# Two layers on one core: in the second layer, a pair's down products one step behind its up products instead of two, with a ring of two activated pairs instead of four

## The chip, the cores and the metric

The kernel runs on one core of a Trainium2 chip. The metric is the device time of one execution in microseconds (us); less is better. Three runs of the kernel before are at hand, and a profile of one execution.

## The reference

`x` is (2, 1024, 256), with a conditioning vector of 256 for each of the two batch entries.

```
# layer 0: a two-product block whose matrices carry a rank-8 part made from the condition
c   = layernorm(cond) * gamma + beta
w   = gelu(c @ W1 + b1) @ W2 + b2            -> a1, b1, a2, b2 per batch entry
mid = gelu(x @ base_down + (x @ a2) @ b2.T)
x   = x + (x + mid @ base_up.T + (b1 * mid summed) @ a1.T)
# layer 1: a mixture of 4 experts (2 chosen per batch entry), and one shared expert
gate = softmax(logits from means over thirds of x, scaled and shifted by the condition)
out  = sum over the top 2 experts e: w_e * mask_e * (gelu(x @ ew1[e] + eb1[e]) @ ew2[e] + eb2[e])
x    = x + out + (gelu(x @ sw1 + sb1) @ sw2 + sb2)      # hidden size 1024
```

## The kernel before

**Products.** All work runs on transposed data: 128 partitions of channels, 512 tokens wide. A float32 product is made from three single-pass products: each operand is rounded to a high part (`_hi`), and what is left is its low part (`_lo`). `product` (L771) issues low weight by high data, high by high, high weight by low data. Every one is a weight load (PEld) and a matrix product (PE) of 128 x 512.

**Visits, steps, pairs.** Layer 1 has 12 visits: the shared expert over four blocks of 512 tokens, then for each batch entry and each of its two chosen experts two blocks. The hidden 1024 channels are 8 tiles of 128, taken as 4 pairs. A visit is thus 4 steps, and there are STEPS = 48 steps `g`, step g being pair g % 4 of visit g // 4.

- `expert_up(g)` (L940) computes two hidden tiles of a pair: 2 tiles x 2 input tiles x 3 = 12 products into two of the four PSUM banks `up_ps`.
- ScalarE, `gelu_ring(g)` (L377), reads each tile twice: gelu into `h_hi` (rounded, L385) and into `act_out` (full, L386).
- VectorE (L738) subtracts: `h_lo = act_out - h_hi`, one operation for the pair, and raises `s_split`.
- `expert_down(g)` (L956) waits for `s_split` and adds the pair's 12 products onto the visit's two output tiles in `down_ps` (tile 0 and tile 1; two sets of banks, used by turns).
- After a visit's fourth pair VectorE adds the two output tiles to `x` (`result`, L688), scaled by the expert's weight over each third of the tokens.

`h_hi` and `h_lo` are rings of RING pairs: gelu(g) and h_lo(g) may write only when down(g - RING) is done.

**The order.** Each engine works off its own list in the order in which it is written; semaphores tie the lists together. TensorE's list for layer 1 is the loop at L992: in step g it issues up(g), then down(g - LAG). With LAG = 2 it begins up(0), up(1), up(2), down(0), up(3), down(1), and ends up(47), down(45), and then the last four parts in an order of their own, L998 to L1002: tile 0 of down(46), tile 0 of down(47), tile 1 of down(46), and `last_halves`, which computes tile 1 of down(47) as two halves of 256 tokens in a bank of their own.

**Beside the loop.** Weights of the next expert are loaded by SP into `landing` (a load is let go by the low part of the unit before), rounded by ScalarE (`weight_hi`, L408) and VectorE (`weight_lo`, L542) at step `split_at(unit, q)` (L184), which depends on LAG for units 2 to 4. In the first steps VectorE also does the routing: at step 0 the aggregates; behind the down products of TensorE's step 2 stands a small product for the gate (L1008); VectorE then makes the logits (`route_logits`, L614 to L623), ScalarE loads another table, takes the exponent (L445) and loads the first table again, and at steps 3 to 5 VectorE picks the experts and makes their weights and biases.

**The tail.** `last_result` (L710) adds the last visit's four pieces to `x`, and SP stores tile 0 (256 KB) and the two halves of tile 1 (128 KB each).

Of the kernel before, what the change touches and what calls it, by code (L numbers as in the profile page):

```python
# [10 lines left out]
KT = D // P  # L11
# [9 lines left out]
N = 512  # L21
# [8 lines left out]
VISITS = [(0, blk) for blk in range(BLOCKS)] + [  # L30
    (1 + b * TOPK + s, b * HALVES + h) for b in range(B) for s in range(TOPK) for h in range(HALVES)]
STEPS = len(VISITS) * PAIRS
LAG = 2
RING = 4
MID_TILES = BLOCKS * KT
MID_PAIRS = BLOCKS

# [28 lines left out]
def build(nc, xT, small, w1, aux, w2, base, experts, out):  # L66
# [7 lines left out]
    with ctx:  # L74
        def sb(name, shape, dt=fp32, stack=ctx):
            return stack.enter_context(nc.sbuf_tensor(name, shape, dt))

        def pb(name, shape):
            return ctx.enter_context(nc.psum_tensor(name, shape, fp32))

        def sem(name):
            return ctx.enter_context(nc.semaphore(name))
# [74 lines left out]
        wb_lo = sb("wb_lo", [P, PAIRS, PIECE], f32r)  # L157
        h_hi = sb("h_hi", [P, RING, 2, N], f32r)
        h_lo = sb("h_lo", [P, RING, 2, N], f32r)

# [5 lines left out]
        down_ps = pb("down_ps", [P, 2 * KT, N])  # L166
# [54 lines left out]
        s_dn = sem("down_pair_done")  # L221
# [20 lines left out]
        def wset(unit, q):  # L242
            hi, lo = sets[unit % 2]
            return hi[:, q, :], lo[:, q, :]


        def free_after(unit, q):
            return max(i for i, (u, _) in enumerate(VISITS) if u == unit - 2) * PAIRS + q


        def split_at(unit, q):
            return 7 + q if unit == 1 else free_after(unit, q) + LAG + 1

# [75 lines left out]
        def _(act):  # L329
# [47 lines left out]
            def gelu_ring(g, bias):  # L377
                pair = MID_PAIRS + g
                act.wait_ge(s_split, pair - 1)
                if g >= RING:  # L380
                    act.wait_ge(s_dn, g - RING + 1)
                for j in range(2):
                    act.wait_ge(s_up, 2 * pair + j + 1)
                    src = up_ps[:, 2 * (pair % 2) + j, :]
                    a.activation(h_hi[:, g % RING, j, :], src, ACT.Gelu_apprx_tanh, **bias(j))  # L385
                    a.activation(act_out[:, pair % 2, j, :], src, ACT.Gelu_apprx_tanh,  # L386
# [66 lines left out]
        def _(dve):  # L453
# [3 lines left out]
            def step(ins):  # L457
                done[0] += 1
                ins.then_inc(s_dve, 1)
                dve.wait_ge(s_dve, done[0])  # L460
# [227 lines left out]
            def result(n):  # L688
                unit, blk = VISITS[n]
                b, h = divmod(blk, HALVES)  # L690
                for dt in range(KT):
                    if dt == 0:
                        dve.wait_ge(s_first, n + 1)
                    else:
                        dve.wait_ge(s_dn, (n + 1) * PAIRS)
                    for third, lo, hi in PARTS[h]:
                        src = down_ps[:, (n % 2) * KT + dt, lo:hi]
                        dst = x[:, blk, dt, lo:hi]
                        if unit == 0:
                            last = v.scalar_tensor_tensor(  # L700
                                dst, src, out_bias[:, b, third, dt:dt + 1], dst, ALU.add, ALU.add)
                        else:
                            last = v.scalar_tensor_tensor(
                                dst, src, third_w[:, unit - 1, third:third + 1], dst, ALU.mult,
                                ALU.add)
                    last.then_inc(s_evac, 1)
# [3 lines left out]
            def last_result():  # L710
                n = len(VISITS) - 1
                unit, blk = VISITS[n]
                b, h = divmod(blk, HALVES)

                def add(dt, psum, at, lo, hi):
                    for third, first, end in PARTS[h]:
                        p, q = max(lo, first), min(hi, end)
                        if p < q:
                            last = v.scalar_tensor_tensor(  # L719
                                x[:, blk, dt, p:q], psum[:, at + p - lo:at + q - lo],  # L720
                                third_w[:, unit - 1, third:third + 1], x[:, blk, dt, p:q],
                                ALU.mult, ALU.add)
                    return last

                dve.wait_ge(s_first, n + 1)
                add(0, down_ps[:, (n % 2) * KT, :], 0, 0, N).then_inc(s_evac, 1)
                dve.wait_ge(s_dn, STEPS - 1)
                step(add(1, down_ps[:, (n % 2) * KT + 1, :], 0, 0, N))
                dve.wait_ge(s_tail, 1)
                add(1, LAST_PS[0], 0, 0, N // 2).then_inc(s_evac, 1)  # L730
                dve.wait_ge(s_dn, STEPS)
                add(1, LAST_PS[1], 0, N // 2, N).then_inc(s_evac, 1)

            for g in range(STEPS):
                if g >= RING:
                    dve.wait_ge(s_dn, g - RING + 1)
# [21 lines left out]
                for n in range(len(VISITS)):  # L758
                    if g == max(n * PAIRS + PAIRS - 1 + LAG, 6):
                        result(n)  # L760
                for u in range(1, UNITS):
                    for q in range(PAIRS):
                        if g == split_at(u, q):
                            weight_lo(u, q)
            last_result()

        @block.tensor
        def _(pe):
            mm = nc.tensor.matmul

            def product(dst, w_hi, w_lo, v_hi, v_lo, start, stop):  # L771
                mm(dst, w_lo, v_hi, start=start, stop=False)  # L772
                mm(dst, w_hi, v_hi, start=False, stop=False)  # L773
                return mm(dst, w_hi, v_lo, start=False, stop=stop)  # L774
# [165 lines left out]
            def expert_up(g):  # L940
                n, q = divmod(g, PAIRS)
                unit, blk = VISITS[n]
                hi, lo = wset(unit, q)
                if g < BLOCKS * PAIRS and q == 0:
                    pe.wait_ge(s_xlo, blk + 1)
                pe.wait_ge(s_wlo, unit * PAIRS + q + 1)
                for j in range(2):
                    tile = MID_TILES + 2 * g + j
                    pe.wait_ge(s_gelu, tile - 3)
                    for k in range(KT):  # L950
                        at = (k * 2 + j) * P
                        last = product(up_ps[:, tile % 4, :], hi[:, at:at + P], lo[:, at:at + P],
                                       x_hi[:, blk, k, :], x_lo[:, blk, k, :], k == 0, k == KT - 1)
                    last.then_inc(s_up, 1)

            def expert_down(g, parts=range(KT)):  # L956
                n, q = divmod(g, PAIRS)
                unit, _ = VISITS[n]
                hi, lo = wset(unit, q)
                pe.wait_ge(s_split, MID_PAIRS + g + 1)  # L960
                ends = PAIRS - 1
                for dt in parts:
                    tile = MID_TILES + n * KT + dt
                    if n == len(VISITS) - 1 and dt == 1:
                        ends = PAIRS - 2
                    if q == 0:
                        pe.wait_ge(s_evac, tile - 3)
                    for j in range(2):
                        at = KT * 2 * P + j * D + dt * P
                        last = product(down_ps[:, tile % 4, :], hi[:, at:at + P], lo[:, at:at + P],  # L970
                                       h_hi[:, g % RING, j, :], h_lo[:, g % RING, j, :],
                                       q == 0 and j == 0, q == ends and j == 1)
                    if dt == 0 and q == PAIRS - 1:
                        last.then_inc(s_first, 1)
                if KT - 1 in parts:
                    last.then_inc(s_dn, 1)
# [14 lines left out]

            for g in range(STEPS + LAG):  # L992
                if g < STEPS:
                    expert_up(g)
                if g == PAIRS + LAG:
                    pe.wait_ge(s_shift, 1)

                if g == STEPS + LAG - 2:  # L998
                    expert_down(STEPS - 2, [0])
                    expert_down(STEPS - 1, [0])  # L1000
                    expert_down(STEPS - 2, [1])
                    last_halves()  # L1002
                elif LAG <= g < STEPS + LAG - 2:
                    expert_down(g - LAG)
                if g == 2:
                    pe.wait_ge(s_gprod, 1)
                    pe.wait_ge(s_evac, MID_TILES)
                    mm(down_ps[:, 2, 0:B * 3 * E], ones[:, :], to_sum[:, :], start=True,  # L1008
                       stop=True).then_inc(s_gate, 1)
# [69 lines left out]
```

## Time and profile before

| | us |
|---|---|
| median of 3 runs | 314.52 |
| lowest to highest | 314.24 to 314.68 |
| the profiled execution's own time | 314.2 |
| its span, first to last instruction | 312.4 |
| TensorE busy in the span | 307.1 |
| VectorE busy | 141.1 |
| ScalarE busy | 171.7 |
| mean granted TensorE clock, share of full speed | 0.999 |

A profile comes from one execution, the median from three; the span is 1.8 us shorter than the execution's own time, which has what lies before the first and behind the last instruction. TensorE's products are pipelined: one lasts 0.39 us in the records while the next starts 0.23 us after it, so the starts and not the durations tell the rate.

### The profile page before, as it was taken

The page shows a single profiled execution, that of the slowest core. Times are in us where ns is not written, and L with a number is a line of the kernel's source. Part 1 is how long each engine was busy: PE and PEld are TensorE (multiplying, and loading weights), DVE is VectorE, ACT ScalarE, POOL GpSimd, SP SyncE. Part 2 cuts the span into 40 slices and gives each one's busy share as a digit, 9 for nine tenths or more (in the row PEclk, how much of TensorE's full clock was granted, in tenths as well). Part 3 has the DMA queues.
Part 4 walks back from the last instruction along what each step waited for, and adds up shares of the span by engine and source line. Part 5 has one row for each costly group of instructions (what it writes and reads, how often), then busy time and mean ns, then how long its engine had stood idle before and what let it go on. Part 6 is the DMA issues. An engine that isn't in the chain of part 4 may idle for free.

```text
span 312.4 us, 3935 instructions
## 1 busy us (share of the span) xinstructions
PE 307.1 (98%) x1536; PEld 252.1 (81%) x1536; DVE 141.1 (45%) x227; ACT 171.7 (55%) x287; POOL 1.4 (0%) x22
## 2 busy tenths in 40 slices
PE   7999999999999999999999999999999999999996
PEld 7676788888888888888888888888888888888885
DVE  2377698757455415346141554143371332412333
ACT  3557699754657453675536665454755445353530
POOL 1000000000000000000000000000000000000000
PEclk9999999999999999999999999999999999999999
DMA  7999500005222300032200224010010000000101
GB/s 278 405 430 414 237 3 0 0 2 184 85 69 76 125 0 2 17 117 68 69 1 0 69 68 134 0 69 0 0 69 0 0 0 3 0 0 0 69 0 67
DMA packets 6802, 24.46 MB, mean 78 GB/s; under 512 B 760, under 2 KB 1016, under 8 KB 5888
## 3 DMA queue, kind: packets, MB, share of 16 engines
q1 hardware_dynamic: 6624, 23.92, 20.8%
q10 hardware_dynamic: 160, 0.30, 0.3%
q8 instruction: 12, 0.20, 0.3%
q14 instruction: 6, 0.05, 0.1%
HBM read 22.12 MB, written 2.10 MB: 78 GB/s over the span
## 4 chain that ended last, share of the span: by engine, by line
PE 86%; DMA 6%; SPq 4%; DVE 2%; issue 1%; DVEq 0%
PE down_ps L772 15%; PE down_ps L773 15%; PE down_ps L774 15%; PE up_ps L774 14%; PE up_ps L772 14%; PE up_ps L773 14%; DMA w1s<-base 6%; SPq L259 2%; SPq L262 1%; DVE x L719 1%; DVE eff L516 0%; DVE eff_lo L522 0%; SPq L273 0%; DVE eff_hi L520 0%; SPq L275 0%
## 5 line engine op out<-in xcount | busy, mean ns | idle before, releaser
L738 DVE TENSOR_TENSOR h_lo<-act_out,h_hi 128x1024 fp32r<-128x1024 f32 x48 | 58.8, 1225 | 146.2 <-ACT act_out L386 146.2
L385 ACT ACTIVATE h_hi<-up_ps,bias_sel 128x512 fp32r<-128x512 f32 x64 | 44.1, 689 | 81.6 <-PE up_ps L774 81.2
L773 PE MATMUL down_ps<-h_hi,wa_hi 128*128 128x512 f32 (+1 forms) x130 | 50.2, 386 | 0.0
L772 PE MATMUL down_ps<-h_hi,wa_lo 128*128 128x512 f32 (+1 forms) x130 | 50.2, 386 | 0.0
L774 PE MATMUL down_ps<-h_lo,wa_hi 128*128 128x512 f32 (+1 forms) x130 | 50.2, 386 | 0.0
L772 PE MATMUL up_ps<-x_hi,wa_lo 128*128 128x512 f32 x128 | 49.9, 390 | 0.0
L774 PE MATMUL up_ps<-x_lo,wa_hi 128*128 128x512 f32 x128 | 49.9, 390 | 0.0
L773 PE MATMUL up_ps<-x_hi,wa_hi 128*128 128x512 f32 x128 | 49.8, 389 | 0.0
L386 ACT ACTIVATE act_out<-up_ps,bias_sel 128x512 f32<-128x512 f32 x64 | 43.6, 682 | 0.0
L385 ACT ACTIVATE h_hi<-up_ps,par 128x512 fp32r<-128x512 f32 x32 | 22.0, 688 | 30.1 <-PE up_ps L774 29.8
L772 PEld LDWEIGHTS down_ps<-h_hi,wa_lo 128*128 128x128 f32 x130 | 24.4, 188 | 5.0
L773 PEld LDWEIGHTS down_ps<-h_hi,wa_hi 128*128 128x128 f32 x130 | 24.4, 188 | 5.0
L774 PEld LDWEIGHTS down_ps<-h_lo,wa_hi 128*128 128x128 f32 x130 | 24.4, 188 | 4.9
L773 PEld LDWEIGHTS up_ps<-x_hi,wa_hi 128*128 128x128 f32 x128 | 24.1, 188 | 5.0
L772 PEld LDWEIGHTS up_ps<-x_hi,wa_lo 128*128 128x128 f32 x128 | 24.0, 188 | 5.0
L774 PEld LDWEIGHTS up_ps<-x_lo,wa_hi 128*128 128x128 f32 x128 | 24.0, 188 | 4.9
L772 PE MATMUL up_ps<-x_hi,wb_lo 128*128 128x512 f32 x64 | 24.9, 389 | 0.0
L774 PE MATMUL up_ps<-x_lo,wb_hi 128*128 128x512 f32 x64 | 24.9, 389 | 0.0
L773 PE MATMUL down_ps<-h_hi,wb_hi 128*128 128x512 f32 x64 | 24.9, 389 | 0.0
L773 PE MATMUL up_ps<-x_hi,wb_hi 128*128 128x512 f32 x64 | 24.9, 389 | 0.0
L772 PE MATMUL down_ps<-h_hi,wb_lo 128*128 128x512 f32 x64 | 24.9, 389 | 0.0
L774 PE MATMUL down_ps<-h_lo,wb_hi 128*128 128x512 f32 x64 | 24.9, 389 | 0.0
(144 smaller groups left out, 336.6 us busy)
## 6 DMA issues: line engine op xcount, KB each, us to landing
landing<-experts SPq DMA_DIRECT2D x20, 512.0 KB, 4.2
w<-w SPq DMA_DIRECT2D x7, 1024.0 KB, 16.3
yT<-x SPq DMA_DIRECT2D x7, 256.0 KB, 2.0
x<-xT SPq DMA_DIRECT2D x3, 512.0 KB, 17.0
w<-w SPq DMA_DIRECT2D x2, 512.0 KB, 11.4
x<-xT SPq DMA_DIRECT2D x2, 256.0 KB, 12.0
par<-small SPq DMA_DIRECT2D x1, 313.0 KB, 4.1
w1s<-w ACTq DMA_DIRECT2D x1, 256.0 KB, 4.3
```

Source lines behind the costliest of these rows:

```text
L259: sp.dma_start(w2s[stage][:, c, :], w2[stage, c, :, :]).then_inc(s_w2[stage][c], 16)
L262: sp.dma_start(x[:, blk, :, :], xT[:, blk, :, :]).then_inc(s_x[blk], 16)
L385: a.activation(h_hi[:, g % RING, j, :], src, ACT.Gelu_apprx_tanh, **bias(j))
L386: a.activation(act_out[:, pair % 2, j, :], src, ACT.Gelu_apprx_tanh, **bias(j)).then_inc(s_gelu, 1)
L719: last = v.scalar_tensor_tensor(x[:, blk, dt, p:q], psum[:, at + p - lo:at + q - lo], third_w[:, unit - 1, third:third + 1], x[:, blk, dt, ...
L738: v.tensor_tensor(h_lo[:, g % RING, :, :], act_out[:, g % 2, :, :], h_hi[:, g % RING, :, :].bitcast(fp32), ALU.subtract).then_inc(s_split, 1)
L772: mm(dst, w_lo, v_hi, start=start, stop=False)
L773: mm(dst, w_hi, v_hi, start=False, stop=False)
L774: return mm(dst, w_hi, v_lo, start=False, stop=stop)
```

## The change

LAG goes from 2 to 1 and RING from 4 to 2. TensorE's list becomes up(0), up(1), down(0), up(2), down(1), and so on, to up(47), down(46), tile 0 of down(47), `last_halves`: the special order of the last two pairs is left out, as down(46) is now issued whole in step 47. VectorE's `last_result` takes the sums in the order in which they now come: first tile 1 of pairs 44 to 46, then tile 0, then the two halves.

Through LAG, `split_at` for units 2 to 4, the step of `result` and the step of TensorE's wait for the logits move one step earlier each; through RING the waits of `gelu_ring` and of VectorE's loop become `s_dn >= g - 1`.

```diff
-LAG = 2
-RING = 4
+LAG = 1
+RING = 2
...
+                dve.wait_ge(s_dn, STEPS - 1)
+                step(add(1, down_ps[:, (n % 2) * KT + 1, :], 0, 0, N))
                 dve.wait_ge(s_first, n + 1)
                 add(0, down_ps[:, (n % 2) * KT, :], 0, 0, N).then_inc(s_evac, 1)
-                dve.wait_ge(s_dn, STEPS - 1)
-                step(add(1, down_ps[:, (n % 2) * KT + 1, :], 0, 0, N))
                 dve.wait_ge(s_tail, 1)
...
                 if g == PAIRS + LAG:
                     pe.wait_ge(s_shift, 1)
-
-                if g == STEPS + LAG - 2:
-                    expert_down(STEPS - 2, [0])
+                if g == STEPS + LAG - 1:
                     expert_down(STEPS - 1, [0])
-                    expert_down(STEPS - 2, [1])
                     last_halves()
-                elif LAG <= g < STEPS + LAG - 2:
+                elif LAG <= g:
                     expert_down(g - LAG)
```

## Rows read from the trace of the kernel before

**Rows 1.** The page: busy time, share and count; the chain that ended last.

```profile
PE 307.1 (98%) x1536; PEld 252.1 (81%) x1536; DVE 141.1 (45%) x227; ACT 171.7 (55%) x287; POOL 1.4 (0%) x22
...
PE 86%; DMA 6%; SPq 4%; DVE 2%; issue 1%; DVEq 0%
```

**Rows 2.** Stretches: from:to, length, busy us of each engine (instructions), clock, DMA share, GB/s.

```profile
48.02:64.57 16.55, 16.55 (x75) 13.74 (x74) 11.46 (x24) 14.23 (x27) 0.00 (x0) 1.00 0.00 1
...
70.00:307.00 237.00, 237.00 (x1047) 196.32 (x1046) 92.97 (x126) 124.17 (x188) 0.00 (x0) 1.00 0.13 43
```

**Rows 3.** Instructions by time (start, us, what), TensorE: first products of up(1), up(2), down(0).

```profile
50.74 0.39 PE L772 MATMUL up_ps<-x_hi,wa_lo 128*128 128x512 f32 x1
...
53.46 0.39 PE L772 MATMUL up_ps<-x_hi,wa_lo 128*128 128x512 f32 x1
...
56.18 0.39 PE L772 MATMUL down_ps<-h_hi,wa_lo 128*128 128x512 f32 x1
```

**Rows 4.** Instructions by time, VectorE: h_lo(0).

```profile
52.41 1.23 DVE L738 TENSOR_TENSOR h_lo<-act_out,h_hi 128x1024 fp32r<-128x1024 f32 x1 [1.20 <-ACT act_out L386]
```

**Rows 5.** Instructions by time, TensorE: down(45)'s first product; first and last half-width product.

```profile
301.23 0.39 PE L772 MATMUL down_ps<-h_hi,wa_lo 128*128 128x512 f32 x1
...
308.03 0.28 PE L772 MATMUL down_ps<-h_hi,wa_lo 128*128 128x256 f32 x1
...
309.34 0.28 PE L774 MATMUL down_ps<-h_lo,wa_hi 128*128 128x256 f32 x1
```

**Rows 6.** Instructions by time, VectorE, the end; then its last add by shape (busy, mean ns).

```profile
302.80 1.22 DVE L738 TENSOR_TENSOR h_lo<-act_out,h_hi 128x1024 fp32r<-128x1024 f32 x1 [4.21 <-ACT act_out L386]
306.87 0.88 DVE L719 SCALAR_TENSOR_TENSOR x<-down_ps,third_w,x 128x170 f32<-128x170 f32 x2 [2.85 <-PE down_ps L774]
...
309.14 1.00 DVE L719 SCALAR_TENSOR_TENSOR x<-down_ps,third_w,x 128x170 f32<-128x170 f32 x3
...
L719 DVE SCALAR_TENSOR_TENSOR x<-down_ps,third_w,x 128x256 f32<-128x256 f32 x1 | 0.5, 474 | 0.0
```

**Rows 7.** Instructions by time: a down product of layer 0 behind a late wait.

```profile
37.83 0.43 DVE L522 TENSOR_TENSOR eff_lo<-eff,eff_hi 128x256 fp32r<-128x256 f32 x1
...
38.31 0.18 PEld L772 LDWEIGHTS down_ps<-mid_hi,eff_lo 128*128 128x128 f32 x1 [0.50 <-DVE eff_lo L522]
38.31 0.50 PE L772 MATMUL down_ps<-mid_hi,eff_lo 128*128 128x512 f32 x1
...
38.65 0.40 PE L773 MATMUL down_ps<-mid_hi,eff_hi 128*128 128x512 f32 x1
```

**Rows 8.** Instructions by time, VectorE: a step with h_lo, result and a weight.

```profile
96.08 1.22 DVE L738 TENSOR_TENSOR h_lo<-act_out,h_hi 128x1024 fp32r<-128x1024 f32 x1 [3.08 <-ACT act_out L386]
97.22 1.65 DVE L700 SCALAR_TENSOR_TENSOR x<-down_ps,out_bias,x 128x170 f32<-128x170 f32 x4
98.79 1.22 DVE L542 TENSOR_TENSOR wb_lo<-landing,wb_hi 128x1024 fp32r<-128x1024 f32 x1
```

**Rows 9.** Instructions by time: the routing's detour, gate product to h_lo(3).

```profile
58.90 0.29 PE L1008 MATMUL down_ps<-to_sum,ones 128*128 128x24 f32 x2
...
59.35 0.39 PE L773 MATMUL up_ps<-x_hi,wa_hi 128*128 128x512 f32 x1
...
60.65 0.21 ACT L445 ACTIVATE probs<-z 128x8 f32<-128x8 f32 x1 [1.71 <-DVE z L623]
...
64.63 1.23 DVE L738 TENSOR_TENSOR h_lo<-act_out,h_hi 128x1024 fp32r<-128x1024 f32 x1 [2.88 <-ACT act_out L386]
```

**Rows 10.** SP's issues by time; then stretches as in rows 2.

```profile
307.77 0.33 SPq L308 DMA_DIRECT2D yT<-x  x1
309.78 0.81 SPq L304 DMA_DIRECT2D yT<-x  x2
...
308.60:309.40 0.80, 0.80 (x9) 0.80 (x7) 0.77 (x3) 0.00 (x0) 0.00 (x0) 1.00 0.85 328
...
310.50:311.60 1.10, 0.00 (x0) 0.00 (x0) 0.00 (x0) 0.00 (x0) 0.00 (x0) 1.00 0.68 238
```

## The prediction

> **What bounds the kernel now.** I read the page's busy times first: the reader is to see that TensorE is busy for 98% of the span, and that the chain of work that ended last lies on TensorE for 86% of it, with a few per cent of DMA before layer 0 [rows 1]. That does not yet say that layer 1 has no gap, so I cut the span into stretches [rows 2]. In the first, from layer 1's first up product (48.02 us) into the routing, and in the second, 237 us of steady loop, TensorE's busy time equals the stretch to the last digit at a granted clock of 1.00 (the level of 2.4 GHz). In the second VectorE is busy 92.97 us and ScalarE 124.17 us of 237.00: both idle about half of it. So in layer 1 time is set by the number of products alone. The change leaves every product in place. It can gain nothing there; it can only lose, by opening a gap. The whole question is how much cover each down product has left.
>
> **The unit.** up(1) starts at 50.74 and up(2) at 53.46 [rows 3]: 12 products take 2.72 us, 0.227 us each. I call this U. up(0) starts one U before 50.74, at 48.02. down(0) starts at 56.18, after up(0), up(1), up(2).
>
> **What the change moves.** No operation is added or removed on any engine and no DMA is; the order of TensorE's list changes. Before, down(g) follows up(g+2). After, it follows up(g+1). What must fit under the cover is the path from up(g)'s end to the end of h_lo(g): two activations of the second tile on ScalarE, then the subtraction on VectorE.
>
> In the steady loop I take this path from the last pair: up(47) ends and the next product starts at 301.23 [rows 5]; h_lo(47) starts at 302.80 and takes 1.22, so it ends at 304.02 [rows 6]. That is 2.79 us after up(47). To this I add the restart of TensorE behind a wait that ends late. One such wait stands in layer 0 [rows 7]: eff_lo ends at 38.26, the weight load and the product behind it start together at 38.31, and the next product starts at 38.65, 0.34 later where the loop's pitch is 0.23. The restart costs 0.05 + 0.11 = 0.16 us. The path is 2.95 us.
>
> Middle of the loop: after the change down(g-2) and up(g), that is 2U = 5.44 us, lie between up(g-1) and down(g-1). 5.44 - 2.95 leaves 2.49 us free in every step. Before, four U (10.88 us) lay between, and 7.93 were free. Cost nothing. Were the cover gone, each of the 46 steps in the middle would cost what it lacks.
>
> The ring of two does not bind either. gelu(g) must wait for down(g-2), which is now issued ahead of up(g) itself: whoever has up(g)'s result has that already. The same holds for h_lo(g). The expert weights' rounding moves one step earlier with LAG (units 2 to 4; unit 1 stays at steps 7 to 10), and the down product that frees the slot moves with it, so its two instructions stand in the same place against TensorE. A step with everything on VectorE has h_lo, the result and a weight's low part: 1.22 + 1.65 + 1.22 = 4.09 us [rows 8], under 5.44. SP's queue: the expert loads are started by the weights' low parts (units 2 to 4 by those of steps 7 on) and stay at least one visit early; the stores of results stand behind them in the same order. GpSimd has no work there.
>
> **The two ends of the loop** are different: there only one U lies between, not two.
>
> Start. down(0) now follows up(0) and up(1) and could start at 53.46 [rows 3]. Its h_lo starts at 52.41 and takes 1.23, so it ends at 53.64 [rows 4]. That is 2.90 after up(0)'s end, 0.11 later than in the loop, as ScalarE comes to gelu(0) from the last rounding of x; nothing of that moves. 53.64 + 0.16 = 53.80: TensorE waits 0.34 us.
>
> End. up(47), down(46), then down(47): one U is 2.72, the path 2.95. TensorE waits 0.23 us. Before, down(45) and half of down(46) lay between, so nothing showed.
>
> Sum: 0.34 + 0.23 = **0.57 us**.
>
> **The routing** is the one place where ScalarE leaves its work: after gelu(2) it loads a table, waits for the logits, takes the exponent and loads the table back. Times before [rows 9]: gate product 58.90, exponent 60.65, h_lo(3) 64.63 to 65.86. So h_lo(3) ends 6.96 us after the gate product. After the change that product stands behind down(1), one U later in the list: 48.02 + 5U + 0.34 = 61.96. h_lo(3) ends at 68.92, restart included 69.08. From the gate product down(3) is 0.22 (the product itself: the second product of up(3) starts at 59.35, where without it up(3) would start at 58.90 and its second product at 59.13) plus up(3), down(2), up(4) = 8.16 later: 70.34. It is free by 1.26 us: half the normal slack, but no stall. Later routing steps are VectorE's alone: h_lo(4) can wait until the 2.49 us of slack are used up, and what stands ahead of it is done in the time between two h_lo, 5.44 less 1.22. Cost nothing; bounds 0 and, if routing took 1.3 us more, a first visible loss.
>
> **The tail.** The last twelve products are of half width: they start at 308.03, and the last one, at 309.34, takes 0.28 and ends at 309.62 [rows 5]. VectorE's last three adds take 1.00 from 309.14 to 310.14, the very last 0.47 of it [rows 6], so that one started at 309.67, both 0.05 after the last product and right behind its neighbour: the two engines were equal. After, VectorE adds the sum of pairs 0 to 2 (output tile 1) while TensorE waits for h_lo(47). Then let F be the end of down(47)'s part for tile 0: it lies 0.16 after the half-width products begin (a product of 0.39 at a pitch of 0.23), so the last one ends at F + 1.43. VectorE has from F the two adds of 0.88 [rows 6], less 0.08 of overlap with the next (starts of 96.08 and 97.22 are 1.14 apart for 1.22, [rows 8]), and two short ones of 0.53: with 0.04 for waking, its last add can start at F + 1.37. TensorE is the later, by little, and the end follows it as before: nothing gained, nothing lost. What moves closer is the store of tile 0, of 256 KB. It was issued at 307.77 and sent between 308.6 and 309.4 (0.8 us at 328 GB/s), the last two were issued from 309.78 on and sent from 310.5 [rows 10]. After, it is issued at F + 0.96, 0.04 behind its adds, and the very last at F + 2.00: 1.04 apart, against 0.8 of sending. Bounds: 0, as these do not meet, and 0.4 if the store between them (128 KB, half as long) pushes the last one back. I take 0.
>
> **Restart, bounds.** Below: 0, if the wait's release hides in TensorE's queue; then the two waits are 53.64 - 53.46 = 0.18 and 2.79 - 2.72 = 0.07, together 0.25 us. Above: a full weight load (0.18) in series in place of 0.11, and 0.05 plus 0.05 for further waking [rows 7], 0.17 more at each end: 0.57 + 0.34 = 0.91. I take the row's 0.16 since that wait is of the same kind (VectorE's result, a down product behind it).
>
> **A rule against the change.** The clock: in the stretches of [rows 2] it is granted 1.00, and the wait of [rows 7], with 0.50 us without a weight load, was followed by products at the 0.23 pitch, so it did not fall there and the sum stays 0.57. Did it fall for one step (2U) to the lower level of 1.2 GHz, where that step takes twice as long, the sum would be 0.57 + 5.44 = 6.0 us. For this the Trainium skill, TensorE: Matmul & The Clock Gate, section "A second HAM failure mode: psum-queue depth-cycling", tells of a kernel whose engine paused briefly between groups of products, so often that its clock went down and up; the sum by it is the 6.0, by the rows the 0.57. The change makes two pauses, each no longer than that of [rows 7], so I go by the rows.
>
> **From sum to time.** The profiled execution took 314.2 us for a span of 312.4; the median of the three runs is 314.52, 0.3 above. On the median: 314.52 + 0.57 = **315.1 us**, +0.18%. A difference of 0.2%, 0.63 us, is about what a measurement of this kernel can tell from none, so my sum sits just under it.
>
> **Rivals.**
> (a) Forecast: both ends stall, 0.45 to 0.7 us in all: 315.0 to 315.2. Chance 0.52, one third of it over 0.63.
> (b) Slower: the restart at the two ends costs more than the layer 0 row shows, as the wait stops the queue of products and the weight loads drawn ahead. It decides from 0.03 more per restart on, 0.19 in place of 0.16 (0.63 in all); price up to 0.91, plus up to 0.4 at the last store: 315.2 to 315.8. For: the row is one sample. Against: it was the same kind of wait. Chance 0.20.
> (c) The waits hide: half or more of each is not there, 314.5 to 314.9. For: the stalls are differences of 0.2 us between numbers of 3. Chance 0.16.
> (d) The middle stalls: the routing takes 1.3 us more than now, or a step lacks cover. 0.1 us a step over 46 steps would give 314.52 + 0.57 + 4.6 = 319.7; a routing longer by 2.3 us, one of stall, 316.1. Against: 2.49 and 1.26 us of slack. Chance 0.05.
> (e) The clock falls for a step after a pause: 6.0 more, about 320.5. For it speaks nothing in the rows; against it [rows 7]. Chance 0.04.
> (f) Smaller rings move the tiles in memory and something runs otherwise by tenths of a us, either way: 0.03.
>
> Within 0.2%: 0.35 + 0.03 + 0.13 + 0.01 = 0.52. Slower: 0.17 + 0.17 + 0.05 + 0.04 + 0.01 = 0.44. Faster by over 0.2%: 0.04 (from c and f); nothing on the path is shortened. Range: (c)'s lower end to (b)'s upper end, 314.5 to 315.9; (d), (e) stay out. The forecast's own range is 315.0 to 315.2.
>
> **What would show it.** In the changed trace, TensorE idle 0.34 us before down(0) and 0.23 before down(47), both released by VectorE's h_lo; none between; h_lo(3) about 1.4 us ahead of down(3); the last add 0.5 us after the last product. Wrong: a gap per step, a granted clock under 1.00, or a last store that lands later against the last add than now.

## The result and the profile after

| | before | after |
|---|---|---|
| median of 20 runs, us | 314.33 | 315.07 |
| lowest to highest | 314.08 to 314.68 | 314.73 to 315.47 |
| profiled execution, us | 314.2 | 314.86 |
| its span, us | 312.4 | 313.1 |

The ratio is 1.0023, 95% interval 1.0017 to 1.0029: 0.72 us slower, with 0.53 to 0.91 for the interval. The forecast was 0.57 (315.1 on the median of three runs). It is a small loss. The ratio lies just beyond the 0.2% that I had set as the bound, and its interval reaches down to 1.0017, so on which side of that bound the loss lies is not settled.

The page of the changed kernel: busy time of each engine, then the chain that ended last.

```profile
PE 308.0 (98%) x1536; PEld 252.1 (81%) x1536; DVE 141.0 (45%) x227; ACT 172.0 (55%) x287; POOL 1.4 (0%) x22
...
PE 82%; DMA 6%; DVE 5%; SPq 3%; ACT 1%; issue 1%; DVEq 0%
```

The counts are those of before [rows 1], and the work per engine is too. The chain has lost 4 points of TensorE and won 3 of VectorE: at the start of layer 1 it now crosses over to VectorE, where TensorE waits for h_lo. This says that there is such a place, not what it costs; a chain that leaves TensorE once may stay with other engines for a while, though TensorE is busy all that time.

Next the instructions of the changed kernel by time, at the start of layer 1 (start, us, what; in brackets the idle time before and who ended it). TensorE, its weight loads, and VectorE:

```profile
48.02 0.39 PE L772 MATMUL up_ps<-x_hi,wa_lo 128*128 128x512 f32 x1
...
53.23 0.39 PE L774 MATMUL up_ps<-x_lo,wa_hi 128*128 128x512 f32 x1
53.70 0.50 PE L772 MATMUL down_ps<-h_hi,wa_lo 128*128 128x512 f32 x1
54.04 0.39 PE L773 MATMUL down_ps<-h_hi,wa_hi 128*128 128x512 f32 x1
...
56.56 0.39 PE L772 MATMUL up_ps<-x_hi,wa_lo 128*128 128x512 f32 x1
```

```profile
53.70 0.19 PEld L772 LDWEIGHTS down_ps<-h_hi,wa_lo 128*128 128x128 f32 x1 [0.50 <-DVE h_lo L738]
```

```profile
52.42 1.23 DVE L738 TENSOR_TENSOR h_lo<-act_out,h_hi 128x1024 fp32r<-128x1024 f32 x1 [1.22 <-ACT act_out L386]
```

Layer 1 begins at the same 48.02, and h_lo(0) is as late as before [rows 4]. It ends at 53.65; down(0) starts at 53.70 and its second product at 54.04, 0.34 later. up(2) starts at 56.56. Without a gap it would have started at 53.46 + 2.72 = 56.18, so this place costs 0.38 us. The products' rows hardly show the gap: by its record the one before lasts to 53.62, and the 0.50 us of down(0)'s first take in another part of it. The starts and the idle time of the weight load do show it.

The same at the end of the loop, TensorE, then VectorE, then SP's stores; last, stretches of the kernel before (the first) and of the changed one (columns as in rows 2, DMA share and GB/s at the end):

```profile
304.33 0.39 PE L772 MATMUL down_ps<-h_hi,wa_lo 128*128 128x512 f32 x1
...
306.83 0.39 PE L774 MATMUL down_ps<-h_lo,wa_hi 128*128 128x512 f32 x1
307.19 0.50 PE L772 MATMUL down_ps<-h_hi,wa_lo 128*128 128x512 f32 x1
307.52 0.40 PE L773 MATMUL down_ps<-h_hi,wa_hi 128*128 128x512 f32 x1
...
308.68 0.28 PE L772 MATMUL down_ps<-h_hi,wa_lo 128*128 128x256 f32 x1
...
310.00 0.28 PE L774 MATMUL down_ps<-h_lo,wa_hi 128*128 128x256 f32 x1
```

```profile
305.91 1.23 DVE L738 TENSOR_TENSOR h_lo<-act_out,h_hi 128x1024 fp32r<-128x1024 f32 x1 [4.21 <-ACT act_out L386]
307.25 0.87 DVE L719 SCALAR_TENSOR_TENSOR x<-down_ps,third_w,x 128x170 f32<-128x170 f32 x2
308.95 1.85 DVE L719 SCALAR_TENSOR_TENSOR x<-down_ps,third_w,x 128x170 f32<-128x170 f32 x5 [0.82 <-PE down_ps L774]
```

```profile
309.85 0.33 SPq L308 DMA_DIRECT2D yT<-x  x1
310.37 0.84 SPq L304 DMA_DIRECT2D yT<-x  x2
```

```profile
309.40:310.50 1.10, 0.22 (x2) 0.02 (x1) 0.74 (x3) 0.00 (x0) 0.00 (x0) 1.00 0.00 0
...
310.60:311.30 0.70, 0.00 (x0) 0.00 (x0) 0.20 (x1) 0.00 (x0) 0.00 (x0) 1.00 0.88 345
311.30:312.30 1.00, 0.00 (x0) 0.00 (x0) 0.00 (x0) 0.00 (x0) 0.00 (x0) 1.00 0.81 283
```

down(46) starts at 304.33 (up(47) has ended), h_lo(47) ends at 307.14, 2.81 later, and tile 0 of down(47) starts at 307.19. The half-width products start at 308.68. From 306.83 they would have started 7 pitches of 0.227 later (a pitch is the time from one product's start to the next one's), at 308.42: 0.26 us. From behind the first place to the last product, the second place included, the windows say (columns as in rows 2):

```profile
53.90:310.00 256.10, 256.10 (x1136) 212.03 (x1135) 105.42 (x159) 135.65 (x205) 0.00 (x0) 1.00 0.12 40
```

TensorE's busy time fills the stretch. By this row alone the gap at 307 would be overlooked: a product lasts 0.39 to 0.50 in the records at a pitch of 0.23, so a pause of 0.26 drowns in it. The rows of the kernel before that fill their stretch in the same way [rows 2] could therefore not rule out a gap of this size either; its products' starts do, as no two in layer 1 are further apart than usual but for the 0.08 us around the gate product. I therefore count from start to start, over the whole of layer 1: first up product to last product takes 309.34 - 48.02 = 261.32 before [rows 5] and 310.00 - 48.02 = 261.98 after. That is 0.66 us, and 0.38 + 0.26 = 0.64 of it stand at the two places. The last add ends at 310.80, 0.66 later than before [rows 6], and the span ends 2.27 behind it (2.28 before): the stores cost nothing more, though they are now sent with no pause between them, where before nothing was sent from 309.4 to 310.5. I call this length of layer 1 (first start to last start) L below. It comes from one profiled execution, and is free of what layer 0 and the stores do from run to run; the kernel before and the three below that have no gap agree on it within 0.01 us.

### The profile page after: what moved, and what is told of

Read it like the earlier page. It is cut to its first block, busy times and chain, and to the rows that moved or that the text cites. A ratio compares the mean times of both kernels' runs of the same rounds, so it can differ in the third digit from the quotient of the medians.

```text
span 313.1 us, 3937 instructions
## 1 busy us (share of the span) xinstructions
PE 308.0 (98%) x1536; PEld 252.1 (81%) x1536; DVE 141.0 (45%) x227; ACT 172.0 (55%) x287; POOL 1.4 (0%) x22
## 4 chain that ended last, share of the span: by engine, by line
PE 82%; DMA 6%; DVE 5%; SPq 3%; ACT 1%; issue 1%; DVEq 0%
PE down_ps L772 14%; PE down_ps L773 14%; PE down_ps L774 14%; PE up_ps L773 13%; PE up_ps L772 13%; PE up_ps L774 13%; DMA w1s<-base 6%; SPq L259 2%; DVE x L554 1%; SPq L262 1%; DVE wa_lo L542 1%; DVE x L719 1%; DVE eff L516 1%; DVE eff_lo L522 1%; DVE mid_lo L547 1%
```

## The experiments

All of them change the changed kernel or the kernel before by a few lines. Each was timed against the kernel before on the same chip (314.32 to 314.34 us in all three sets of runs).

**Cover the start alone.**

```diff
+                elif g == 2:
+                    expert_down(0)
+                    expert_down(1)
-                elif LAG <= g:
+                elif 2 < g:
                     expert_down(g - LAG)
```

> TensorE's list begins up(0), up(1), up(2), down(0), down(1) and then goes on with a lag of one; the ring stays at two and the end is that of the changed kernel. Theory of the two ends: the 0.38 us wait ahead of down(0) is gone and the 0.26 ahead of down(47) stays, so the time is 0.25 to 0.35 us over the kernel before and 0.3 to 0.45 under the changed one. Rival, the loss lies in the ring or in the smaller tiles' places in memory: the time stays at the changed kernel's, 0.7 over the kernel before. h_lo(3) should come some 0.5 to 0.7 us ahead of down(3), as gelu(2) now has to wait for down(0) behind up(2).

Measured: 314.51 us, ratio 1.0008 (0.9999 to 1.0017), 0.17 over the kernel before by the medians, 0.26 by L (261.58). The interval of the ratio just takes in no difference at all, so it is L that shows the loss. By the medians I had expected 0.25 to 0.35 over the kernel before and 0.3 to 0.45 under the changed one; it is 0.17 over and 0.56 under, while L, at 0.26 and 0.40, is as expected. The gap ahead of down(0) is gone, that ahead of down(47) is there (306.37 to 306.73 from start to start). h_lo(3) ends at 69.43, 0.53 ahead of down(3) at 69.96. The ring of two is still in place, and it is not what costs.

**Cover the end alone.**

```diff
-RING = 2
+RING = 4
...
-                if g == STEPS + LAG - 1:
+                if g == STEPS - 1:
+                    expert_down(STEPS - 3)
+                    expert_down(STEPS - 2, [0])
                     expert_down(STEPS - 1, [0])
+                    expert_down(STEPS - 2, [1])
                     last_halves()
-                elif LAG <= g:
+                elif LAG <= g < STEPS - 2:
                     expert_down(g - LAG)
```

VectorE's `last_result`, left out here, is in the order of the kernel before again.

> The lag stays one in the loop, but the end of TensorE's list is that of the kernel before (up(46), up(47), down(45), tile 0 of down(46), tile 0 of down(47), tile 1 of down(46), two halves), for which the ring has four pairs. Theory of the two ends: only the 0.38 us ahead of down(0) stays, so 0.35 to 0.45 us over the kernel before. Rival, the ring or memory: all of the loss is gone, as the ring is four again.

Measured: 314.67 us, ratio 1.0011 (1.0002 to 1.0020), 0.33 over the kernel before (a little under the expected 0.35 to 0.45), 0.42 by L (261.74). The ring is four again and the start's loss is there all the same, so the ring is not its cause. The two losses add up: 0.26 + 0.42 = 0.68 against 0.66.

**Cover both.** The two edits together, ring of four, lag of one in between.

> Both ends covered, the lag of one in the 44 steps between, ring of four. Theory of the two ends: the time of the kernel before within 0.1 us, and TensorE without a gap from the first up product of layer 1 to the last product. Rival, each step of lag one costs something too small for a record (0.01 us or so a step): 0.3 to 0.5 us remain.

Measured: 314.36 us, ratio 1.0001 (0.9992 to 1.0010). TensorE's first up product of layer 1 and its last product:

```profile
48.08 0.39 PE L772 MATMUL up_ps<-x_hi,wa_lo 128*128 128x512 f32 x1
...
309.40 0.28 PE L774 MATMUL down_ps<-h_lo,wa_hi 128*128 128x256 f32 x1
```

L is 309.40 - 48.08 = 261.32, that of the kernel before to the last digit. 44 steps of lag one cost nothing measurable.

**Make h_lo come sooner instead.** The order, lag and ring of the changed kernel stay.

```diff
+                if g in (0, STEPS - 1):
+                    dve.wait_ge(s_gelu, 2 * (MID_PAIRS + g) + 1)
+                    v.tensor_tensor(h_lo[:, g % RING, 0, :], act_out[:, g % 2, 0, :],
+                                    h_hi[:, g % RING, 0, :].bitcast(fp32), ALU.subtract)
+                    dve.wait_ge(s_gelu, 2 * (MID_PAIRS + g) + 2)
+                    v.tensor_tensor(h_lo[:, g % RING, 1, :], act_out[:, g % 2, 1, :],
+                                    h_hi[:, g % RING, 1, :].bitcast(fp32),
+                                    ALU.subtract).then_inc(s_split, 1)
+                else:
...
```

Behind `else` stands the one operation as it was.

> The changed kernel, ring of two and lag of one, but for pairs 0 and 47 VectorE takes h_lo in two operations, the first as soon as the first tile's activation is there. That makes the path from the up products to the down products 0.5 us shorter at both ends, more than either wait. Theory that the waits are late h_lo: the time of the kernel before within 0.1 us (0.7 us under the changed one). Rival, a cost of the order itself (a product behind a wait that is barely in time still pays a restart of 0.1 to 0.2): 0.2 to 0.4 us over the kernel before.

Measured: 314.33 us, ratio 1.0002 (0.9993 to 1.0011), L 261.33. Instructions by time of this kernel, VectorE and then TensorE at the start:

```profile
51.21 0.69 DVE L739 TENSOR_TENSOR h_lo<-act_out,h_hi 128x512 fp32r<-128x512 f32 x1
52.37 0.69 DVE L742 TENSOR_TENSOR h_lo<-act_out,h_hi 128x512 fp32r<-128x512 f32 x1 [0.46 <-ACT act_out L386]
```

```profile
53.13 0.39 PE L783 MATMUL up_ps<-x_lo,wa_hi 128*128 128x512 f32 x1
53.36 0.39 PE L781 MATMUL down_ps<-h_hi,wa_lo 128*128 128x512 f32 x1
```

h_lo(0) is complete at 53.06, 0.30 ahead of the place of down(0) at 53.36, and the product follows at the ordinary pitch of 0.23. Its weight load starts at 53.14, 0.08 behind h_lo's end and 0.22 ahead of the product; in the changed kernel, behind the wait, load and product both start at 53.70. So the order by itself is free, and so are the ring of two, the smaller tiles and the new order of `last_result`, which all stay here; what costs is h_lo ending behind its product's place, and being in time by 0.3 us is enough to pay no restart (the time from h_lo's end until products flow again, less their ordinary pitch). This is the changed kernel without its loss; no kernel here is faster than the one before.

**The ring alone.** `RING = 2` in the kernel before, lag two.

> The kernel before with the ring of two pairs alone; the lag stays two. Now gelu(g) waits for down(g-2), which TensorE issues behind up(g), so ScalarE starts one unit (2.72 us) later in each step; the path from there to h_lo takes about 4 us and 8.2 us of products cover it. Theory of the two ends: no gap, the time of the kernel before within 0.1 us. Rival, the ring costs: a gap per step or the 0.7 us of the changed kernel.

Measured: 317.95 us (316.98 to 318.97), ratio 1.0110 (1.0090 to 1.0131), 3.6 us slower. My expectation failed. The median stands between two groups: three executions took 316.98, 317.28 and 317.36 us at a mean granted clock of 1.000, and three took 318.55, 318.82 and 318.97 us at 0.995. The profile is of one of the second group (318.55). TensorE and ScalarE by time, then windows of the end:

```profile
303.70 0.39 PE L774 MATMUL down_ps<-h_lo,wa_hi 128*128 128x512 f32 x1
...
305.06 0.39 PE L774 MATMUL down_ps<-h_lo,wa_hi 128*128 128x512 f32 x1
307.99 0.79 PE L772 MATMUL down_ps<-h_hi,wa_lo 128*128 128x512 f32 x1 [2.53 <-DVE h_lo L738]
308.58 0.63 PE L773 MATMUL down_ps<-h_hi,wa_hi 128*128 128x512 f32 x1
```

```profile
300.47 0.70 ACT L386 ACTIVATE act_out<-up_ps,bias_sel 128x512 f32<-128x512 f32 x1
304.18 0.69 ACT L385 ACTIVATE h_hi<-up_ps,bias_sel 128x512 fp32r<-128x512 f32 x1 [3.02 <-issue]
```

```profile
290.00:305.00 15.00, 15.00 (x68) 12.43 (x67) 5.25 (x7) 5.95 (x11) 0.00 (x0) 1.00 0.10 36
...
308.00:311.20 3.20, 3.20 (x8) 2.52 (x9) 0.25 (x1) 0.00 (x0) 0.00 (x0) 0.50 0.00 0
311.40:313.90 2.50, 2.50 (x17) 2.14 (x16) 1.72 (x5) 0.00 (x0) 0.00 (x0) 1.00 0.27 105
```

There is one gap, ahead of down(47). With a lag of two and a ring of two gelu(47) waits for down(45), which stands behind up(47): down(45)'s last product runs from 303.70 to 304.09, ScalarE starts at 304.18, and h_lo(47) at 306.71 in place of 302.80 [rows 6]. In the middle 8.2 us of products cover that, as I had worked out; but at the end only down(45) and half of down(46) are left, and I had not looked there. The pause is 2.93 - 0.23 = 2.70 us. L grew by 4.37, so 1.67 are left. They are in the products of the second window, where the granted clock is 0.50, the level of 1.2 GHz, and the products of 512 columns start 0.43 us apart. Some 0.14 of it would be there at full clock too (0.11 at the first product and 0.03 in those behind it, as in the changed kernel), so the lower clock costs about 1.53 us. The two groups agree: their medians are 1.54 apart (318.82 and 317.28), and the group at 1.000 is 2.94 over the kernel before, where pause and restart are 2.84.

**Three pairs in the ring.** `RING = 3` in the kernel before, lag two.

> The kernel before (lag two, its own end) with a ring of three pairs. The ring of two under a lag of two made TensorE wait once, 2.7 us ahead of down(47), as gelu(47) there waits for down(45), which stands behind up(47). With three pairs gelu(47) waits for down(44), which stands ahead of up(47). Theory that a lag of L wants a ring of L + 1: the time of the kernel before within 0.1 us and no gap. Rival, any ring under four shows at the end: 0.3 us or more over it.

Measured: 314.33 us, ratio 1.0001 (0.9992 to 1.0010), L 261.33. So a ring of one pair more than the lag was enough here, two for a lag of one and three for a lag of two, and at a lag of two one pair less cost the time above. A ring of one at a lag of one was not run.

**How much cover the middle has.** Two or three operations of VectorE on a tile of their own (`extra`, which nothing reads) ahead of h_lo in six steps (19, 27, 35, 38, 42, 46) of the changed kernel; the diff is that of two, the other has `range(3)`.

```diff
+        extra = sb("extra", [P, 3, KT, N])
...
                 dve.wait_ge(s_gelu, 2 * (MID_PAIRS + g) + 2)
+                if g in (19, 27, 35, 38, 42, 46):
+                    for i in range(2):
+                        v.tensor_tensor(extra[:, i, :, :], x[:, 0, :, :], x[:, 0, :, :],
+                                        ALU.subtract)
```

> The changed kernel with two more operations of VectorE (each as long as h_lo, on tiles that nothing reads) ahead of h_lo in six steps of the middle: h_lo comes 2.28 us later there. Slack as predicted, 2.49 us: no gap, the time of the changed kernel within 0.2 us. Rival, the middle has less cover than said: up to 2.3 us x 6 more.

Measured: 315.01 us, ratio 1.0019 (1.0010 to 1.0028), L 261.96 against the 261.98 of the changed kernel: 2.28 us of delay in each of six steps cost nothing.

> The same with three operations, 3.42 us. Slack of 2.45 us (2.49 less 0.04, the restart being 0.20): a wait of 0.97 us in each of the six steps, 5.8 us in all, so about 320.9. Rival, the clock falls behind pauses of about 1 us: twice 2.72 us or more on top at each, 330 or more, and a granted clock under 0.99.

Measured: 320.56 us, ratio 1.0201 (1.0187 to 1.0216). VectorE and then TensorE by time at the first of the six, and windows around it:

```profile
153.64 3.50 DVE L742 TENSOR_TENSOR extra<-x 128x1024 f32<-128x1024 f32 x3 [4.06 <-ACT act_out L388]
157.05 1.22 DVE L744 TENSOR_TENSOR h_lo<-act_out,h_hi 128x1024 fp32r<-128x1024 f32 x1
```

```profile
157.28 0.39 PE L780 MATMUL up_ps<-x_lo,wb_hi 128*128 128x512 f32 x1
158.33 0.50 PE L778 MATMUL down_ps<-h_hi,wb_lo 128*128 128x512 f32 x1 [0.66 <-DVE h_lo L744]
158.66 0.39 PE L779 MATMUL down_ps<-h_hi,wb_hi 128*128 128x512 f32 x1
```

```profile
156.00:158.30 2.30, 1.67 (x8) 1.05 (x6) 2.27 (x3) 1.86 (x4) 0.00 (x0) 1.00 0.00 0
158.40:164.00 5.60, 5.60 (x25) 4.62 (x26) 2.89 (x5) 1.74 (x3) 0.00 (x0) 1.00 0.00 1
```

h_lo comes 157.05 - 153.64 = 3.41 us later. From 157.28 to 158.66 there are 1.38 us where two pitches would be 0.45: a gap of 0.93 with its restart, the same in all six. So the middle's cover is 3.41 - 0.93 = 2.48 us, and the two kernels bracket it from both sides. L grew by 5.47 over the changed kernel's: six gaps of 0.93 and some 0.03 each in the products behind make 5.76, and the 0.26 ahead of down(47) is gone, since the wait in step 46 now stands ahead of down(46) and gives h_lo(47) the time. That leaves 5.50.

## Why the prediction was right, and where it was short

**The time and the sum.** The changed kernel took 315.07 us where 315.1 was forecast, but that closeness is in part luck: the forecast stood on a median of three runs, 314.52, and the twenty runs of the same kernel gave 314.33. From there the sum of 0.57 leads to 314.90. What was forecast is the difference, and it is 0.72 by the ratio and 0.66 by L, a little beyond my own 0.45 to 0.7 by the one and inside it by the other.

**What bounds it; nothing to gain.** Right. The same work, TensorE without a gap in the middle, no saving anywhere; with both ends covered the lag of one takes exactly the old length.

**Middle of the loop, 2.49 us free.** Right, and the best-tested step: no loss at 2.28 us of delay, 0.93 at 3.41, which gives 2.48.

**The ring of two does not bind.** Right for a lag of one (shown with the ring of two kept and the loss gone, and with a ring of four and the loss there). The reason given, that down(g-2) is issued ahead of up(g), is what the ring of two under a lag of two lacks.

**Start, 0.34 us.** The place and the releaser were right; it measured 0.38. **End, 0.23 us.** Measured 0.26. The term that was mis-sized is the restart: I took 0.16 from the one row of layer 0 [rows 7]. In the changed kernel it is 0.05 to the restart, 0.11 at the first product, and 0.03 more in the products behind it (the eleven from 54.04 to 56.56 take 2.52 where 11 pitches are 2.49; before down(47)'s half-width products five take 1.16 where 1.13 would do). I had counted the first two and not the third. That makes 0.19 at each place, with 0.01 more for h_lo(0) and 0.02 for the path at the end: 0.57 becomes 0.66. The two places, counted from start to start, give 0.64, and the whole of L 0.66; 0.02 is what rounding leaves open. Why the products behind the first are late too, no run here shows.

**The routing, slack 1.26.** Right: h_lo(3) ends at 69.03, down(3) starts at 70.42, 1.39 apart where 1.26 + 0.16 = 1.42 was worked out.

**The tail at nothing.** The price was right, one of its reasons was not. Last product to last add's end is 0.52 us in both (310.28 to 310.80, 309.62 to 310.14), and 2.27 against 2.28 from there to the span's end. SP issued the store of tile 0 at 309.85, and the last two from 310.37. I had said that the stores do not meet; the windows show them sent back to back, at a DMA share of 0.88 and 0.81 with no empty stretch between. Still the last one was not pushed back by anything that the span shows.

**The clock.** Right for this change: 1.00 behind both pauses. The Trainium skill's page TensorE: Matmul & The Clock Gate, section "A second HAM failure mode: psum-queue depth-cycling", tells of short pauses between groups that made the clock go down and up. This trace does not show that: even the six pauses of 0.93 us in the kernel with three delays left it at 1.00 in the windows beside the first and at 1.000 as the mean over the kernel. By the page one would have feared it, by the measurement not for pauses so short and rare. One pause of 2.70 us did lower the clock, in three of six executions of the kernel with the ring alone.

**The classes.** Here the forecast was on the wrong side by a little, as far as the interval lets one say. I gave 0.52 to a change within 0.2% and 0.44 to slower, and the ratio is 1.0023. Rival (b) named the point: it decides from 0.03 more per restart on, and 0.03 it was. The rest, 0.72 by the ratio against 0.65 by the two spans (313.07 and 312.42), is inside the interval of 0.53 to 0.91 and I don't explain it.

## What to carry to other kernels

Where a software pipeline's depth is cut, the middle of the loop and its two ends are different cases: the middle keeps two stages of cover per step, the ends have only one, and an end is worth a line of its own in the sum. The loss there can be bought back without the depth in the middle: by covering just the first and last item (at the end this was run with a ring of four only), or by splitting the last operation of the path so that its first part starts earlier, which kept the ring of two. The ring's size too is to be checked at the ends: lag + 1 places were enough here, and one fewer was free in the middle and cost a pause at the end. And for a few tenths of a us on a pipelined engine, count from start to start over a long stretch: busy time doesn't show them.

## What the runs showed of the hardware that I had not expected

With the ring of two under a lag of two, TensorE's clock, in the profiled execution, fell behind a single pause of 2.70 us, after some 257 us of products at a granted 1.00: at 308.00 to 311.20 it is 0.50 (1.2 GHz), products of 512 columns 0.43 us apart, and from 311.40 on it is 1.00 again. Of the 1.67 us on top of the pause about 1.53 are the clock's. But it did not fall each time: of the six executions of that same program three have a mean granted clock of 0.995 and take 318.55 to 318.97 us, and three have 1.000 and take 316.98 to 317.36 us. What decides between the two is not shown here. Six pauses of 0.93 us, 17 to 45 us apart, did not move it in the profiled execution, and the other three executions of that kernel have a mean of 1.000 as well. Such a pause can thus cost about half as much again by the clock, and a median over few runs stands somewhere between two times that do occur.
